# Interleaved graph layers and interleaved LSTM scales in a two-layer GNN kernel

### What is the reference?

```python
h = relu(layernorm(x))
h = relu(einsum('mn,bnd->bmd', U.T, h) @ W1 + b1) @ W2 + b2
x = x + einsum('nm,bmd->bnd', U, h)
h = relu(layernorm(x))
h = relu(einsum('ts,bsh->bth', adj, h @ Wg0 + bg0))
h = relu(einsum('ts,bsh->bth', adj, h @ Wg1 + bg1))
for p in range(1, 5):
    nw = 256 // p
    wins = h[:, :nw * p].reshape(32 * nw, p, 128)
    last = lstm_last(Wih[p-1], Whh[p-1], bih[p-1], bhh[p-1], wins)   # p steps, gates i, f, g, o
    h = h.at[:, arange(nw) * p + p - 1].set(last.reshape(32, nw, 128))
x = x + h
```

### What was edited?

On ScalarE, TensorE and VectorE the three loops of the graph layers become one loop over c up to 3 x 16, in which the products back through U come one step later and ahead of the weight product of that step, and in which ScalarE's relu of an adjacency layer stands two steps behind the eviction. The first LSTM unit's gate products go ahead of the last product of the second adjacency layer. The units follow `ORDER`, in which scales 1 and 2 alternate with scales 3 and 4 of the preceding set; cell and hidden state of scales 1 and 2 get tiles of their own, and the waits for a hidden state name the unit that made it. Ahead of z's transposes TensorE makes eight products of 512 columns that nobody reads, five after `pick_ready` and three after `z_norm`.

```diff
-    PHASE = {p: [(p, t, None) for t in range(p)] for p in range(2, N_SKIP + 1)}
-    PHASE[1] = [(1, 0, 0), (1, 0, 1)]
+    ORDER = ((1, 0, 0), (3, 0, None), (1, 0, 1), (3, 1, None), (3, 2, None), (4, 0, None),
+             (2, 0, None), (4, 1, None), (2, 1, None), (4, 2, None), (4, 3, None))
     SETS = PAIRS // SLOTS
     UNITS = []
     for r in range(SETS + 1):
-        for p in range(1, N_SKIP + 1):
-            gr = r if p <= 2 else r - 1
+        for un in ORDER:
+            gr = r if un[0] <= 2 else r - 1
             if 0 <= gr < SETS:
-                UNITS += [(gr, un, q) for un in PHASE[p] for q in range(SLOTS)]
+                UNITS += [(gr, un, q) for q in range(SLOTS)]
+    AT = {unit: u for u, unit in enumerate(UNITS)}
...
+        def cell_at(p, q, n):
+            return (Vh, VT)[q // 2][:, q % 2, 0:n] if p <= 2 else cell[:, q, 0:n]
+
+        def hst_at(p, q, n):
+            return (RT, MT)[q // 2][:, q % 2, 0:n] if p <= 2 else hst[:, q, 0:n]
...
-            for c in range(PAIRS + 5):
+            for c in range(3 * PAIRS + 2):
                 if c < PAIRS:
                     act.wait_ge(S["l0_agg"], c + 1)
                     if c >= 2:
                         act.wait_ge(S["l0_o"], c - 1)
                     a(hid[:, c % 2], bank[c % 2][:], ACT.Relu, bias=bias_col[:, 0:1]).then_inc(S["l0_hids"], 1)
-                if c >= 4 and c % 2 == 0 and (c - 4) // 2 < GROUPS:
-                    gr = (c - 4) // 2
+                if PAIRS <= c < 2 * PAIRS:
+                    i = c - PAIRS
+                    act.wait_ge(S["l1_agg"], i + 1)
+                    if i >= 2:
+                        act.wait_ge(S["l1_y_ps"], i - 1)
+                    a(aggs[:, i % 2], bank[i % 2][:], ACT.Copy).then_inc(S["l1_aggs"], 1)
+                if 2 * PAIRS <= c < 3 * PAIRS:
+                    i = c - 2 * PAIRS
+                    act.wait_ge(S["l1_agg2"], i + 1)
+                    if i < 2:
+                        act.wait_ge(S["l1_y_ps"], PAIRS - 1 + i)
+                    else:
+                        act.wait_ge(S["l1_z_ps"], i - 1)
+                    a(aggs[:, i % 2], bank[4 + i % 2][:], ACT.Copy).then_inc(S["l1_agg2s"], 1)
+                gr = (c - 5) // 2
...
+                if PAIRS + 2 <= c < 2 * PAIRS + 2:
+                    i = c - PAIRS - 2
+                    act.wait_ge(S["l1_ys"], i + 1)
+                    a(H[:, :, 2 * i:2 * i + 2], H[:, :, 2 * i:2 * i + 2], ACT.Relu).then_inc(S["l1_y"], 1)
+                if c >= 2 * PAIRS + 2:
+                    i = c - 2 * PAIRS - 2
+                    act.wait_ge(S["l1_zs"], i + 1)
+                    v = HT[:, 2 * i:2 * i + 2]
+                    a(v, v, ACT.Relu).then_inc(S["l1_z"], 1)
...
+            spare = WlT[:, 0, 0].rearrange("p g d -> p (g d)")
+            pe.wait_ge(S["wlt_cp"], 1)
+            pe.wait_ge(S["pick_ready"], 1)
+            for _ in range(5):
+                mm(bank[7][:], idf, spare, start=True, stop=True)
+            pe.wait_ge(S["z_norm"], 1)
+            for _ in range(3):
+                mm(bank[7][:], idf, spare, start=True, stop=True)
...
+            def gate_products(u):
+                gr, (p, t, part), q = UNITS[u]
+                c = SLOTS * gr + q
+                n = 256 if p == 1 else 2 * (N // p)
+                for gt in ("f", "i", "g", "o"):
+                    if gt == "f" and t == 0:
+                        continue
+                    i = GATE[gt]
+                    last = mm(gate_at(p, q, i), WlT[:, 0, p - 1, i, :], window(c, p, t, part), start=True, stop=(t == 0))
+                    if t:
+                        last = mm(gate_at(p, q, i), WlT[:, 1, p - 1, i, :], hst_at(p, q, n), start=False, stop=True)
+                last.then_inc(S["gate_ps"], 1)
...
-            for c in range(PAIRS + 2):
+            for c in range(3 * PAIRS + 1):
                 if c < PAIRS:
                     if c >= 2:
                         pe.wait_ge(S["l0_hids"], c - 1)
                     aggregate(c % 2, c, U).then_inc(S["l0_agg"], 1)
-                if 1 <= c <= PAIRS:
-                    e = c - 1
-                    pe.wait_ge(S["l0_hids"], e + 1)
-                    if e >= 2:
-                        pe.wait_ge(S["l0_os"], e - 1)
-                    for j in range(4):
-                        last = mm(bank[4 + e % 2][:, j * P:(j + 1) * P], hid[:, e % 2, j * P:(j + 1) * P], W2s[:], start=True, stop=True)
-                    last.then_inc(S["l0_o"], 1)
-                if c >= 3 and c % 2:
-                    gr = (c - 3) // 2
+                if c >= 4 and c % 2 == 0 and (c - 4) // 2 < GROUPS:
+                    gr = (c - 4) // 2
                     pe.wait_ge(S["u_cp"], 2)
                     pe.wait_ge(S["l0_os"], 2 * gr + 2)
...
-
-            for c in range(PAIRS + 1):
-                if c < PAIRS:
-                    pe.wait_ge(S["ln2_relu"], c + 1)
-                    if c >= 2:
-                        pe.wait_ge(S["l1_aggs"], c - 1)
-                    aggregate(c % 2, c, adjT).then_inc(S["l1_agg"], 1)
-                if c >= 1:
+                if 1 <= c <= PAIRS:
                     e = c - 1
+                    pe.wait_ge(S["l0_hids"], e + 1)
+                    if e >= 2:
+                        pe.wait_ge(S["l0_os"], e - 1)
+                    for j in range(4):
+                        last = mm(bank[4 + e % 2][:, j * P:(j + 1) * P], hid[:, e % 2, j * P:(j + 1) * P], W2s[:], start=True, stop=True)
+                    last.then_inc(S["l0_o"], 1)
+                if PAIRS <= c < 2 * PAIRS:
+                    i = c - PAIRS
+                    pe.wait_ge(S["ln2_relu"], i + 1)
+                    if i >= 2:
+                        pe.wait_ge(S["l1_aggs"], i - 1)
+                    else:
+                        pe.wait_ge(S["l0_hids"], PAIRS - 1 + i)
+                    aggregate(i % 2, i, adjT).then_inc(S["l1_agg"], 1)
+                if 2 * PAIRS <= c < 3 * PAIRS:
+                    i = c - 2 * PAIRS
+                    pe.wait_ge(S["l1_y"], i + 1)
+                    if i >= 2:
+                        pe.wait_ge(S["l1_agg2s"], i - 1)
+                    aggregate(4 + i % 2, i, adjT).then_inc(S["l1_agg2"], 1)
+                if PAIRS < c <= 2 * PAIRS:
+                    e = c - PAIRS - 1
                     pe.wait_ge(S["l1_aggs"], e + 1)
...
-            for c in range(PAIRS + 1):
-                if c < PAIRS:
-                    pe.wait_ge(S["l1_y"], c + 1)
-                    if c >= 2:
-                        pe.wait_ge(S["l1_agg2s"], c - 1)
-                    aggregate(4 + c % 2, c, adjT).then_inc(S["l1_agg2"], 1)
-                if c >= 1:
-                    e = c - 1
+                if 2 * PAIRS < c:
+                    e = c - 2 * PAIRS - 1
+                    if e + 1 == PAIRS:
+                        pe.wait_ge(S["wlt_cp"], 8)
+                        gate_products(0)
                     pe.wait_ge(S["l1_agg2s"], e + 1)
...
                 c = SLOTS * gr + q
-                n = 256 if p == 1 else 2 * (N // p)
-                if u < SLOTS:
-                    pe.wait_ge(S["l1_z"], PAIRS)
-                else:
-                    pe.wait_ge(S["gate_act"], u + 1 - SLOTS)
-                    if p > 1:
-                        pe.wait_ge(S["h_rdy"], u + 1 - SLOTS)
-                if (p, t) == (3, 0):
-                    pe.wait_ge(S["third_rdy"], gr + 1)
-                if part == 0 and gr >= 3:
-                    pe.wait_ge(S["out_add"], SLOTS * (gr - 3) + q + 1)
-                for gt in ("f", "i", "g", "o"):
-                    if gt == "f" and t == 0:
-                        continue
-                    i = GATE[gt]
-                    last = mm(gate_at(p, q, i), WlT[:, 0, p - 1, i, :], window(c, p, t, part), start=True, stop=(t == 0))
-                    if t:
-                        last = mm(gate_at(p, q, i), WlT[:, 1, p - 1, i, :], hst[:, q, 0:n], start=False, stop=True)
-                last.then_inc(S["gate_ps"], 1)
-                if (p, t) == (4, 1) and gr:
+                if u:
+                    if u < SLOTS:
+                        pe.wait_ge(S["l1_z"], q + 1)
+                        pe.wait_ge(*(None, (S["l1_ys"], PAIRS), (S["l1_agg2s"], PAIRS), (S["l1_zs"], PAIRS))[u])
+                    else:
+                        pe.wait_ge(S["gate_act"], u + 1 - SLOTS)
+                        before = {(2, 0): (1, 0, 1), (4, 0): (3, 2, None)}.get((p, t), (p, t - 1, None) if t else None)
+                        if before:
+                            pe.wait_ge(S["h_rdy"], AT[gr, before, q] + 1)
+                    if (p, t) == (3, 0):
+                        pe.wait_ge(S["third_rdy"], gr + 1)
+                    if part == 0 and gr >= 3:
+                        pe.wait_ge(S["out_add"], SLOTS * (gr - 3) + q + 1)
+                    gate_products(u)
+                if (p, t) == (4, 2) and gr:
                     give_back(c - SLOTS, 2 * q + 1)
...
```

(88 more changed lines are left out.)

### Where does the old version spend its time?

How to read it: one execution, slowest core, us unless ns; L and a number is a source line. 1 busy time by engine, 2 the same in 40 slices (tenths; PEclk the granted TensorE clock), 3 DMA queues, 4 the chain that set the end, 5 groups by cost and what they waited for, 6 DMA issues and landing times.

```text
span 1658.9 us, 25312 instructions
## 1 busy us (share of the span) xinstructions
PE 1289.4 (78%) x5985; PEld 1068.8 (64%) x5985; DVE 1259.3 (76%) x6154; ACT 609.9 (37%) x2116; POOL 397.7 (24%) x2138
## 2 busy tenths in 40 slices
PE   6999999999976667777264444519878899999997
PEld 5777888888865555555143333507656588889897
DVE  7898988888888888888999999993732255555555
ACT  1222222222233444222121212402223386868676
POOL 5333333333345555555100000120000011000100
PEclk9999999999999999999887775769989999999999
DMA  7000000000000000000000000000000000000001
GB/s 166 1 1 1 1 1 1 2 1 1 2 1 1 1 1 1 1 1 1 0 1 0 1 0 1 1 0 1 1 1 1 0 1 1 1 1 26 1 27 52
DMA packets 23402, 12.64 MB, mean 8 GB/s; under 512 B 5075, under 2 KB 22230, under 8 KB 23254
## 3 DMA queue, kind: packets, MB, share of 16 engines
q1 hardware_dynamic: 23254, 11.03, 2.7%
HBM read 6.83 MB, written 4.19 MB: 7 GB/s over the span
## 4 chain that ended last, share of the span: by engine, by line
DVE 47%; PE 33%; issue 9%; POOL 6%; ACT 4%; DVEq 1%; POOLq 0%
PE bank L873 10%; PE bank L875 6%; DVE A L1001 4%; DVE RC L1089 4%; PE bank L647 3%; DVE O L1097 3%; PE bank L650 3%; DVE O L983 3%; DVE pa L1085 3%; DVE O L1093 2%; DVE junk L953 2%; DVE zc L995 2%; DVE wk L987 2%; PE bank L791 2%; PE bank L818 2%
## 5 line engine op out<-in xcount | busy, mean ns | idle before, releaser
L592 ACT ACTIVATE H<-bank,gate_b 128x128 f32<-128x128 f32 (+2 forms) x624 | 213.4, 438 | 81.9 <-PE bank L875 79.3
L650 PEld LDWEIGHTS bank<-O 128*128 128x128 f32 x764 | 201.3, 344 | 0.0
L873 PE MATMUL bank<-O,WlT 128*128 128x128 f32 (+1 forms) x896 | 192.0, 328 | 7.8 <-DVE O L1366 5.6
L659 PE MATMUL bank<-O,y 128*128 128x2 f32 x510 | 142.4, 349 | 65.5 <-DVE y L953 59.7
L647 PE MATMUL bank<-ident,O 128*128 128x128 f32 x382 | 148.2, 457 | 47.6 <-DVE O L983 35.6
L467 ACT ACTIVATE ncp<-pc,RC 128x2 f32<-128x2 f32 (+1 forms) x254 | 74.9, 295 | 292.4 <-DVE RC L974 292.4
L659 PEld LDWEIGHTS bank<-O,y 128*128 128x128 f32 x510 | 128.4, 312 | 77.5 <-issue 72.4
L875 PE MATMUL bank<-H,WlT 128*128 128x128 f32 (+2 forms) x768 | 169.1, 301 | 0.0
L873 PEld LDWEIGHTS bank<-O,WlT 128*128 128x128 f32 x896 | 148.1, 192 | 24.6 <-issue 7.3
L650 PE MATMUL bank<-O 128*128 128x1 f32 x764 | 162.7, 305 | 0.0
L667 PE MATMUL bank<-ident,pc 128*128 128x128 f32 x381 | 147.7, 456 | 5.4 <-DVE pc L972 2.2
(11 more groups left out here) (381 smaller groups left out, 3059.2 us busy)
## 6 DMA issues: line engine op xcount, KB each, us to landing
X<-in_x SPq DMA_DIRECT2D x2, 2048.0 KB, 13.9
out<-X SPq DMA_DIRECT2D x32, 128.0 KB, 1.9
adj_sb<-in_adj SPq DMA_DIRECT2D x1, 256.0 KB, 3.0
W1s<-in_L_gnn_W SPq DMA_DIRECT2D x1, 64.0 KB, 10.2
W2s<-in_L_gnn_W SPq DMA_DIRECT2D x1, 64.0 KB, 3.2
Wg0s<-in_L_gnn_Wg SPq DMA_DIRECT2D x1, 64.0 KB, 3.0
Wg1s<-in_L_gnn_Wg SPq DMA_DIRECT2D x1, 64.0 KB, 3.6
Wl<-in_L_gnn_Wih SPq DMA_DIRECT2D x1, 0.5 KB, 6.6
```

What stands on the lines that cost most here:

```text
L592: ins = a(gates[:, q, i, 0:n], gate_at(p, q, i), fn, bias=gate_b[:, p - 1, i:i + 1])
L650: ins = mm(bank[0][:, 0:1], R[:, b, k, 0:1].to_broadcast([P, P]), R[:, b, k, 0:1], start=(b == bl[0]), stop=(b == 1))
L659: ins = mm(sb_[:, 0:2], y[:, 1:2].to_broadcast([P, P]), R[:, 1, k, :], start=True, stop=(k >= P - 1))
L873: last = mm(gate_at(p, q, i), WlT[:, 0, p - 1, i, :], window(c, p, t, part), start=True, stop=(t == 0))
```

### How fast was the old version?

| | |
|---|---|
| time, median of 3 runs | 1660.71 us (1658.88 to 1660.86) |
| profiled execution, own time | 1660.92 us |
| its span | 1658.9 us |
| PE busy | 1289.4 us (78%) |
| DVE busy | 1259.3 us (76%) |
| ACT busy | 609.9 us (37%) |
| chain that ended last, by engine | DVE 47%, PE 33%, issue 9%, POOL 6%, ACT 4% |

### Did it help?

Faster: a run takes 2.9% less time than it did.

| | before | after |
|---|---|---|
| time, median | 1660.78 us (1658.88 to 1661.10, 4 runs) | 1611.89 us (1610.80 to 1614.86, 4 runs) |
| ratio after to before, 95% interval | | 0.9711 (0.9694 to 0.9728) |
| profiled execution's span | 1658.9 us | 1609.0 us |
| first product of layer one to the LSTM (before: first unit, after: second unit) | 193.7 us | 154.0 us |
| LSTM from there to the end | 336.6 us | 330.2 us |

What follows compares the result with a forecast made beforehand. TensorE was taken to set the time from z's transposes to the graph layers' end. Gains of 37 (graph layers), 2 (unread products), 6 (LSTM) and 1 (first unit ahead) sum to 46 us: 1614 us predicted, between 1605 and 1627.

Steps and rivals of the forecast that it cites:

- Graph layers, 37 us predicted: Layer one to the first LSTM product: 193.7 us should approach TensorE's 154.8 us of products, gaining 37 of 38.9 us.
- 2 us for filling the pipe: Graph layers: 2 of the 38.9 us between stretch and product sum were left for fill, not counted as gain.
- Products ahead of z's transposes, 2 us predicted: Before layer one: sixteen 256-column products at the full clock give 3.1 us back, less about 1, so 2 us.
- about 1 for unread products that end late: Before z's transposes: about 1 us taken off the 3.1 us gain because unread products may end late.
- 6 us predicted for the order: LSTM mixed rounds: 82.0 us each with TensorE busy 78.8; at most about 10 us over three, 6 counted.
- 1 for the first unit ahead: Start of the LSTM: the first unit running ahead was to gain 1 us.
- The 3 us that the prediction took off for the copies: First mixed LSTM round: GpSimd's copies for scale 3 have less lead, so some 3 us was taken off.
- The way to a slower kernel: Second layer norm: ScalarE's root and relu ahead of needed work, 48 us stall, about 1663 us; slower given 0.03.

### Why was the prediction right?

The main cause is that TensorE no longer waits inside the graph layers. From layer one's first product to the LSTM it took 193.7 us; in the changed kernel it takes 154.0 us with the first LSTM unit's 1.29 in it, and TensorE is busy in all of it at the full clock. The busy times of this stretch before, and of a part of it (us, busy time of TensorE, weight loads, VectorE, ScalarE, GpSimd, then the granted clock, DMA share, GB/s):

```profile
1128.58:1322.27 193.69, 167.19 (x736) 120.88 (x736) 80.18 (x272) 57.15 (x106) 0.00 (x0) 0.96 0.00 1
...
1205.00:1231.00 26.00, 19.44 (x68) 14.15 (x69) 10.64 (x41) 6.31 (x13) 0.00 (x0) 0.78 0.00 1
```

and two lines of TensorE's timeline before, the longest wait and one of the 27 short ones (start, us, instructions, idle before and its releaser):

```profile
1220.57 2.08 PE L833 MATMUL bank<-Wg0s,Wl 128*128 128x128 f32 x8 [5.86 <-ACT Wl L572]
...
1250.90 1.16 PE L833 MATMUL bank<-Wg0s,Wl 128*128 128x128 f32 x8 [0.20 <-ACT Wl L572]
```

So 26.5 us of the 193.7 were idle, and the products took 14.5 us more than the 152.7 that they take back to back in the changed kernel: those right behind a wait take longer (a product back through U 3.67 us against 3.43), and around the two longest waits, where the granted clock was 0.78, the lower clock added some 5 us (an estimate from the timeline's rows). Both parts go with the waits.

With the three loops alone put back the kernel took 1653.8 us: 41.9 of the 48.9 us are lost again. With the unread products alone left out it took 1615.7 us, 3.8 us more than the changed kernel, and with the old LSTM order alone 1617.9 us, 6.0 more. These sum to 51.7 us, 2.8 over the whole; the kernel with three loops took 196.1 us for the graph stretch against 193.7 before, with the same 26.5 us idle and more of its products at the lower clock, which is 2.4 of the 2.8.

Point by point:

- **Graph layers, 37 us predicted, 41.0 measured** (193.7 against 154.0 less 1.29). The prediction set TensorE's products back to back, 154.8 us, against the stretch and left 2 us for filling the pipe. The mechanism was right and the size low by 4. The sum of the products was taken with 3.67 us for a product back through U; that is its time after a wait, and back to back it takes 3.43, so the sum is 152.9 us, and 152.7 was measured. And the 2 us for the filling of the pipe were not needed: TensorE had no idle time in the stretch.
- **Inside that, two parts.** One loop whose relu is again right behind its own pair's eviction made the kernel 15.5 us slower than the changed one, 13.1 of it in the graph stretch; the lag of two steps alone, in the three loops of before, made the kernel before 19.6 us faster, 17 of it there. So the lag is worth 13 to 17 us, and the one loop the rest: with the lag alone the stretch still took 176.7 us, of which 17.2 idle: 5.25 and 5.85 us between layer one and the first adjacency layer, 0.9 us ahead of each of five products back through U, and 1.5 us before the LSTM. That the back products come a step later was not tried apart from the one loop. What held TensorE in a pair was ScalarE's program order: its relu waited for VectorE's addition while the next pair's eviction, which TensorE needed, stood behind it.
- **Products ahead of z's transposes, 2 us predicted, 3.4 measured in the trace** (8.19 us from the transposes to layer one's first product before, 4.84 after). The 3.8 us between the medians hold some clock of the LSTM too: without the unread products 26 and 24 gate instructions there took 7.54 and 5.38 us against 6.26 and 3.70 in the profiled executions. The step that was mis-sized is "about 1 for unread products that end late": z was signed at 1119.65 us and the transposes began at 1119.79, 0.1 us later than they would have.
- **LSTM, 6 us predicted for the order and 1 for the first unit ahead, 5.1 measured together** (336.6 us against 330.2 and the first unit's 1.29). The two later mixed rounds fell from 82.0 to 79.0 and 79.2 us, and the first, in which TensorE waits 3.5 us for GpSimd's copies, gained nothing: 81.2 against 80.8. The 3 us that the prediction took off for the copies fit that. With four other units put into that wait the kernel took 1610.8 us, no clear gain: a wait of 1.95 us for a hidden state and a spell at the lower clock came in its place. The 1 us for the first unit ahead did not show: to the end of scale 2 the first round took 32.5 us with that unit in it and 32.0 before, with a new wait of 2.12 us for a hidden state of scale 1. The first unit ahead was not tried by itself.
- **The way to a slower kernel did not happen.** The prediction gave ScalarE's waits for the second layer norm's statistics a small chance of eating the gain. They fell from 34.7 us (longest 10.7) to 4.5 us (longest 0.7) in this stretch. In the program the root now stands one step later, and VectorE takes a group's statistics ahead of the normalisation of the group before; no run tells the two apart.
- Terms that ran low (graph layers, unread products) outweigh the one that ran high (LSTM): 46 us predicted, 48.9 measured.

### What carries over to other kernels?

On an engine that works in program order, put an operation that waits for another engine's answer behind the evictions that the busiest engine needs next; two steps of lag took out 27 waits of 0.20 us and two of 1.93 us here, with the slower product behind each, and needed no new buffer. Sum the busiest engine's back-to-back times over a stretch, and where the sum is well under the stretch, look at the seams between loops as well as at the period inside them. Before filling a wait with other work, see which dependence that work was keeping apart.

### What did the runs show of the hardware?

The clock did not fall in every execution for the same idle time. In the changed kernel TensorE is idle for 2.12 us before the first products of scale 2 and for 3.45 us before those of scale 3, and the products after either run at the full level. The busy times of the stretches behind these two idle times, in the changed kernel:

```profile
1290.29:1298.00 7.71, 7.71 (x34) 6.11 (x35) 4.04 (x11) 7.71 (x23) 0.00 (x0) 1.00 0.00 1
...
1318.50:1330.00 11.50, 11.44 (x67) 10.85 (x68) 5.29 (x17) 10.29 (x33) 0.00 (x0) 1.00 0.01 1
```

and in the kernel with the relu's lag taken back, which has the same two idle times (2.12 and 3.46 us) and the same products:

```profile
1303.40:1311.00 7.60, 7.60 (x28) 6.30 (x29) 3.56 (x10) 6.71 (x21) 0.00 (x0) 0.78 0.00 1
...
1332.90:1345.00 12.10, 12.04 (x52) 11.46 (x53) 4.38 (x14) 9.08 (x29) 0.00 (x0) 0.76 0.01 1
```

There the granted clock (third from the end of a row) is 0.78 and 0.76, part of each stretch at 1.2 and the rest at 2.4 GHz; 26 gate instructions take 7.54 us against 6.26, and 24 take 6.47 against 3.70. These 4 us and the 13.1 of its graph stretch make the 17.1 us between the two profiled executions (1626.1 and 1609.0 us). That kernel had short waits ahead of the stretch which the changed kernel has not. The kernel whose LSTM units differ only in the first mixed round, later than the first of these idle times, is the better comparison: up to there its code is that of the changed kernel, and still the clock fell behind the same 2.12 us in its execution:

```profile
1289.74 7.54 PE L822 MATMUL bank<-O,WlT 128*128 128x256 f32 x26 [2.12 <-DVE O L1408]
...
1289.74:1297.40 7.66, 7.66 (x28) 6.42 (x29) 3.51 (x10) 6.78 (x20) 0.00 (x0) 0.78 0.00 1
```

The Trainium skill, "TensorE: Matmul & The Clock Gate", Part 1, says that the clock follows how busy TensorE has lately been, and that how many products run cold differs from run to run. These traces agree, with 6.26 and 7.54 us for the same 26 instructions. A difference of 1 to 4 us between two kernels with such idle times is therefore not to be put down to their code from one trace alone.
